# Macaron block on one core: the last tiles' work moved from VectorE to ScalarE and GpSimd, the low expert rows added earlier, one root on ScalarE, the constant row in four parts

### What does this kernel compute?

```python
x = x + 0.5 * ffn(layernorm(x), gate_w, gate_up_w, down_w)
x = x + mamba(layernorm(x), W_in, W_conv, ..., ln_gamma, ln_beta, W_out, b_out)
x = x + 0.5 * ffn(layernorm(x), gate_w, gate_up_w, down_w)

def ffn(h):                                   # 8 experts, F = 512, the best 2 of each token
    topw, sel = top_k(softmax(h @ gate_w.T), 2)
    topw = topw / sum(topw)
    gate, up = split(h @ gate_up_w[e].T)
    out_e = (up * gelu(gate)) @ down_w[e].T
    return sum over the 2 experts of topw * out_e

def mamba(h):                                 # width 128, state N = 16
    x_in, z = split(h @ W_in.T)
    gate = silu(causal_conv4(x_in) + b_conv) * z
    delta = softplus(gate @ W_dt.T + b_dt);  B, C = split(gate @ W_xproj.T)
    s[t] = exp(delta * A) * s[t-1] + delta * B * gate          # for each of 16 states
    y = layernorm(sum_n s * C + h) * ln_gamma + ln_beta
    return y @ W_out.T + b_out
```

### What was edited?

Of the last two tiles of each expert layer (37 and 38), `h_act` is no longer VectorE's: ScalarE copies the up product from PSUM to SBUF (`up_copy`) and GpSimd multiplies it by gelu, between its scatters. The `y_copy` of the last four tiles (35 to 38) goes to ScalarE. VectorE adds all the pieces of the low rows right behind its own last tile, then the high rows. In the middle, the preparation of weights on VectorE (`setup`) moves from the layer's last tiles to its sixth, that on TensorE ahead of the last down product, and ten of the filling products (`keep_clock`) are left out; the root for group 0 becomes exp(-0.5 ln v) on ScalarE; the Silu table is loaded and group 0's turned rows are copied ahead of out_gate; out_c is made after the statistics of group 0. GpSimd adds the constant row to x group by group behind state 6 of each group's 16 steps.

```diff
...
 PUT_AFTER = RING + TURN_AHEAD + DOWN_AFTER
+GIVEN = 2
+GIVEN_H, GIVEN_Y = NT - GIVEN, NT - GIVEN - DOWN_AFTER
 LEAST_TILES = T * TOPK // P
...
 ACT_ABS_AT, ACT_RELU_AT, ACT_EXP_AT, ACT_LN_AT = 8, 9, 9, 11
-POOL_DELTA_AT, POOL_GATE_AT = 11, 12
+POOL_CONSTANT_AT, POOL_DELTA_AT, POOL_GATE_AT = 6, 11, 12
 ACT_BT_AT, PE_U_AT, ACT_U_AT = 10, 12, 15
...
 assert GU == 2 * FC * D
+assert GIVEN < TAIL and DOWN_AFTER == 2 and HEAD > 0
 assert HEAD + LOOPS * UNROLL == NT - TAIL and UNROLL % RING == 0 and UNROLL % 6 == 0
...
+
+def given(i, start):
+
+    return isinstance(i, int) and i >= start
...
 def within(t):
...
         neg_a = sb("neg_a", [P, N])
+        log_var = sb("log_var", [P, GC])
         turned_out = sb("turned_out", [P, 2 * P])
...
         scaled = sb("scaled", [P, 2, GC, D])
+        up_rows = scaled[:].rearrange("p s c d -> p s (c d)")
         sb_decay = sb("sb_decay", [P, 2, GT])
...
         up_done, hact_done = sem("up_done"), sem("hact_done")
+        up_copied = sem("up_copied")
         down_done, y_ready = sem("down_done"), sem("y_ready")
...
             def add_output(q):
...
                 pool.wait_ge(out_scaled_s, q + 1)
+                pool.wait_ge(cb_added, q + 1)
                 pool.tensor_tensor(x[:, grp(q), :].rearrange("p c d -> p (c d)"),
...
+
+                def h_act(t):
+
+                    slot = t % UNROLL
+                    pool.wait_ge(up_copied, l * GIVEN + t - GIVEN_H + 1)
+                    pool.wait_ge(hact_done, 2 * (t0 + t))
+                    pool.wait_ge(down_done, t0 + t - H_SLOTS + 1)
+                    for i, half in enumerate(HALVES):
+                        pool.wait_ge(gelu_done, 2 * (t0 + t) + i + 1)
+                        pool.tensor_tensor(hact[:, slot % H_SLOTS, half], up_rows[:, (t - GIVEN_H) % 2, half],
+                                           gelu[:, slot % 2, half], ALU.mult).then_inc(hact_done, 1)
...
                         put(t - PUT_AFTER)
+                    if t - PUT_AFTER == GIVEN_Y - 1:
+                        h_act(GIVEN_H)
+                    if t - PUT_AFTER == GIVEN_Y + 1:
+                        h_act(GIVEN_H + 1)
...
             def mamba():
-                rsqrt(1, 0)
                 rsqrt(1, 1)
...
                 pool.wait_ge(xn_ready, 2 * GROUPS)
-                pool.tensor_tensor(x[:], x[:], spread(out_c[:], 1, [P, C, D]), ALU.add).then_inc(cb_added, 1)
-                pool.wait_ge(cb_added, 1)
+
+                def add_constant(q):
+                    rows = x[:, bass.ds(q * GC, GC), :]
+                    pool.tensor_tensor(rows, rows, spread(out_c[:], 1, [P, GC, D]), ALU.add).then_inc(cb_added, 1)
...
                 def add_delta(q):
...
                 def prepare(q, n):
+                    if n == POOL_CONSTANT_AT:
+                        add_constant(q)
                     if n == POOL_DELTA_AT:
...
                     step(GROUPS - 1, n, False)
+                    if n == POOL_CONSTANT_AT:
+                        add_constant(GROUPS - 1)
...
+                def up_copy(t, slot):
+                    act.wait_ge(up_done, t0 + t + 1)
+                    nc.scalar.copy(up_rows[:, t - GIVEN_H, :], ps[:, UP_BANK[slot % 2], :]).then_inc(up_copied, 1)
+
+                def y_copy(t, slot):
+                    r = slot % RING
+                    act.wait_ge(down_done, t0 + t + 1)
+                    act.wait_ge(y_ready, t0 + t)
+                    act.wait_ge(scattered[r], (l * PER_SLOT[r] + t // RING) * 16)
+                    nc.scalar.copy(ysb[:, r, :], ps[:, RESULT_BANK[slot % 2], 0:D]).then_inc(y_ready, 1)
+
                 def step(i, slot, rounds):
...
                     act_gelu(i, slot)
+                    if given(i, GIVEN_H):
+                        up_copy(i, slot)
+                    for lag in lags_of_step(i):
+                        if given(i, GIVEN_Y + lag):
+                            y_copy(i - lag, slot - lag)
                     if within(i + TURN_AHEAD):
...
+
+            def last_copy(l):
+
+                r = (NT - 1) % RING
+                act.wait_ge(down_done, (l + 1) * NT)
+                act.wait_ge(y_ready, (l + 1) * NT - 1)
+                act.wait_ge(scattered[r], ((l + 1) * PER_SLOT[r] - 1) * 16)
+                nc.scalar.copy(ysb[:, r, :], ps[:, RESULT_BANK[(NT - 1) % UNROLL % 2], 0:D]).then_inc(y_ready, 1)
...
             def mamba():
                 def input_silu(q):
...
+                def root(g):
+
+                    act.wait_ge(var_ready, GROUPS + g + 1)
+                    nc.scalar.activation(log_var[:], var_e[:, grp(g)], ACT.Ln).then_inc(act_order, 1)
+                    order[0] += 1
+                    act.wait_ge(act_order, order[0])
+                    nc.scalar.activation(rstd[:, grp(g)], log_var[:], ACT.Exp, scale=-0.5).then_inc(rstd_ready, 1)
+
...
                 nc.scalar.copy(out_w[:], ps[:, SETUP_BANK[1], 0:P]).then_inc(setup_copied, 1)
+                last_copy(0)
+                root(0)
                 act.wait_ge(router_mm, 1)
                 nc.scalar.copy(turned_out[:], ps[:, SETUP_BANK[0], 0:2 * P]).then_inc(router_copied, 1)
+                load_table(ACT.Silu, 0)
+                copy_turned(1, 0)
                 act.wait_ge(router_mm, 2)
                 nc.scalar.copy(out_gate[:], ps[:, SETUP_BANK[1], 0:2 * E]).then_inc(router_copied, 1)
-                load_table(ACT.Silu, 0)
-                copy_turned(1, 0)
                 copy_turned(1, 1)
...
             ffn(1)
+            last_copy(1)
...
             def setup():
                 pe.wait_ge(consts_ready, 1)
+                pe.wait_ge(gelu_done, 2 * NT)
+                pe.wait_ge(xT_ready, NT)
                 for k in range(TAPS):
...
                 tile_steps(pe, step)
+                if l == 0:
+                    setup()
                 down(NT - 1, (NT - 1) % UNROLL)
...
             def mamba():
...
-                setup()
-                keep_clock(10)
                 pe.wait_ge(setup_copied, 3)
...
                 pe.transpose(ps[:, SETUP_BANK[0], P:2 * P], out_c[:], ident).then_inc(router_mm, 1)
+                keep_clock(4)
+                turn_group(1, 0)
                 pe.wait_ge(router_copied, 1)
...
                 m.then_inc(router_mm, 1)
-                keep_clock(4)
-                turn_group(1, 0)
                 convolve(0)
+                pe.wait_ge(router_copied, 2)
                 turn_group(1, 1)
...
                 def step(i, slot, rounds):
...
                         read_expert(i + TURN_AHEAD + 1, slot + TURN_AHEAD + 1)
-                    h_act(i, slot)
+                    if not given(i, GIVEN_H):
+                        h_act(i, slot)
                     for lag in lags_of_step(i):
-                        y_copy(i - lag, slot - lag, rounds(-lag))
+                        if not given(i, GIVEN_Y + lag):
+                            y_copy(i - lag, slot - lag, rounds(-lag))
                     if within(i + TURN_AHEAD):
                         up_weights(i + TURN_AHEAD, slot + TURN_AHEAD)
-                    if l == 0 and isinstance(i, int) and i == NT - TAIL:
+                    if l == 0 and isinstance(i, int) and i == HEAD - 1:
                         setup()
...
                 tile_steps(dve, step)
-                y_copy(NT - 1, (NT - 1) % UNROLL, (NT - 1) // RING)
...
             def add_lo(l, i):
...
-                add_lo(0, 0)
-                add_lo(0, 1)
+                for i in range(len(PIECES[0])):
+                    add_lo(0, i)
                 add_hi(0, 0)
                 add_hi(0, 1)
+                moved_statistics(1)
                 output_constant()
-                moved_statistics(1)
-                add_lo(0, 2)
                 normalise(1, 0)
                 add_hi(0, 2)
-                add_lo(0, 3)
                 moved_statistics(2)
...
                 normalise(1, 1)
-                add_lo(0, 4)
                 moved_statistics(3)
...
             ffn(1)
-            add_lo(1, 0)
             for i in range(len(PIECES[1])):
-                if i + 1 < len(PIECES[1]):
-                    add_lo(1, i + 1)
+                add_lo(1, i)
+            for i in range(len(PIECES[1])):
                 add_hi(1, i)
...
```

### What does the profiler show before the change?

The page is one execution under the profiler, slowest core; times in us unless marked ns, Lnnn a source line. Parts: engine busy times, 40 slices in busy tenths (PEclk is TensorE's granted clock), DMA queues, the critical chain, the costliest instruction groups (busy, mean ns, idle before and its releaser), DMA issues.

```text
span 435.2 us, 10171 instructions
## 1 busy us (share of the span) xinstructions
PE 393.2 (90%) x2678; PEld 306.6 (70%) x2679; DVE 298.3 (69%) x798; ACT 231.1 (53%) x588; POOL 281.6 (65%) x264
## 2 busy tenths in 40 slices
PE   8789999999999799999989989992699999999990
PEld 5349999999999344443433435671499999999990
DVE  4875555555556978998979979889745555555547
ACT  3735444444444258985958958134564444444420
POOL 2147777787744234787787878765477777777431
PEclk9869999999999999999999999997799999999995
DMA  7953111111243005654554444001111111112235
GB/s 247 378 195 92 50 48 41 49 43 45 42 128 108 1 0 170 199 146 145 159 146 151 154 143 149 1 2 49 63 53 51 46 44 44 44 45 47 44 115 179
DMA packets 21599, 41.98 MB, mean 96 GB/s; under 512 B 4605, under 2 KB 6148, under 8 KB 21312
## 3 DMA queue, kind: packets, MB, share of 16 engines
q1 hardware_dynamic: 16576, 32.29, 22.8%
q0 software_dynamic: 4992, 9.32, 8.0%
HBM read 34.12 MB, written 8.39 MB: 98 GB/s over the span
## 4 chain that ended last, share of the span: by engine, by line
PE 63%; DVE 13%; issue 9%; POOL 8%; ACT 4%; DMA 2%; POOLq 0%; DVEq 0%; ACTq 0%
PE ps L936 32%; PE ps L961 16%; POOL shared L579 6%; PE ps L1096 4%; DVE ring_space L1529 3%; PE ps L931 2%; DVE x L1432 1%; DVE stats L1239 1%; DMA xg<-xn_rows,get_i 1%; DVE x L1443 1%; PE ps L862 1%; PE ps L1076 1%; PE ps L1069 1%; PE ps L888 1%; PE ps L1162 1%
## 5 line engine op out<-in xcount | busy, mean ns | idle before, releaser
L936 PE MATMUL ps<-xT,w_now 128*128 128x128 f32 x1248 | 152.6, 275 | 0.9 <-ACT xT L655 0.7
L936 PEld LDWEIGHTS ps<-xT,w_now 128*128 128x128 f32 x1248 | 145.8, 192 | 1.7 <-ACT xT L655 1.2
L1395 DVE TENSOR_TENSOR hidden<-ps,hidden 128x256 f32<-128x256 f32 x156 | 58.9, 419 | 87.0 <-PE ps L936 87.0
L530 POOL DMA_INDIRECT expert_rows<-ysb,put_i x78 | 84.1, 1078 | 43.5 <-DVE ysb L1403 36.4
L672 ACT ACTIVATE hidden<-ps 128x256 f32<-128x256 f32 x156 | 51.4, 381 | 110.3 <-PE ps L936 110.2
L522 POOL DMA_INDIRECT xg<-xn_rows,get_i x78 | 80.2, 1028 | 41.2 <-PE ps L931 14.0
L961 PE MATMUL ps<-w_down,hidden 128*128 x624 | 82.1, 275 | 0.0
L579 POOL TENSOR_TENSOR shared<-ring_space,w_now 128x512 f32<-128x512 f32 x48 | 62.0, 1302 | 23.5 <-DVE ring_space L1529 15.1
L961 PEld LDWEIGHTS ps<-w_down,hidden 128*128 128x128 f32 x624 | 75.7, 192 | 0.1
L1096 PE MATMUL ps<-shared,consts 128*128 128x512 f32 x128 | 66.9, 627 | 6.4 <-POOL shared L579 6.3
L665 ACT COPY w_now<-w_gate_up 128x512 f32 x78 | 48.1, 620 | 7.0 <-issue 7.0
(11 more groups left out here) (184 smaller groups left out, 426.0 us busy)
## 6 DMA issues: line engine op xcount, KB each, us to landing
w_now<-c_rows SPq DMA_DIRECT2D x48, 256.0 KB, 3.2
w_gate_up<-in_experts SPq DMA_DIRECT2D x8, 512.0 KB, 8.3
shared<-c_rows SPq DMA_DIRECT2D x16, 256.0 KB, 3.5
xn_rows<-xn SPq DMA_DIRECT2D x8, 256.0 KB, 4.1
w_down<-in_experts SPq DMA_DIRECT2D x1, 2048.0 KB, 11.4
ring_space<-expert_rows SPq DMA_DIRECT2D x2, 1024.0 KB, 5.3
xg<-xn_rows,get_i POOLq DMA_INDIRECT x78, 2.7
expert_rows<-ysb,put_i POOLq DMA_INDIRECT x78, 2.4
```

The costliest lines, as they stand in the source:

```text
L530: pool.indirect_dma_start(out=y_dram[l], in_=ysb[:, t % RING, :], in_offset=None, out_offset=bass.IndirectOffsetOnAxis(ap=put_i[:, t:t + 1 ...
L936: m = pe.matmul(ps[:, bank, f * P:(f + 1) * P], w_now[:, slot % W_SLOTS, first + f * P:first + (f + 1) * P], xT[:, slot % X_SLOTS, :], sta ...
L1395: dve.tensor_tensor(hact[:, slot % H_SLOTS, half], ps[:, UP_BANK[slot % 2], half], gelu[:, slot % 2, half], ALU.mult).then_inc(hact_done, 1)
```

### What were the times without the change?

| what | value |
|---|---|
| median of three runs | 437.67 us (436.55 to 440.35) |
| the profiled execution | 437.01 us, span 435.2 us, granted TensorE clock 0.966 |
| busy: PE, DVE, ACT, POOL | 393.2, 298.3, 231.1, 281.6 us |
| chain that ended last, by engine | PE 63%, DVE 13%, issue 9%, POOL 8%, ACT 4% |
| load of a ScalarE function table (ACT_TABLE_LOAD), each | 1.28 us |
| load of the 1 MB of lo_rows, issue to landing | 5.3 us (issued at 124.8 and at 411.5) |
| load of hi_rows, issue to landing | 2.1 to 4.4 us, median 3.7 |
| store of a piece of the output, issue to landing | 2.0 to 3.2 us, median 2.4 |
| VectorE after the scans' start: delta (L1491), then gate x delta (L1493), both 128 x 512 | 2.14 us, then 0.69 us |

### What did the forecast say?

TensorE was taken to set the tile loops, left alone, and VectorE the end. End -2.0, middle -1.8, delta -0.8 and scans +0.8 summed to -3.8 us: 433.8 us, 8 times in 10 between 430.8 and 437.3.

### Faster or slower?

The edit cost 1.0% of the run time.

The changed kernel took 443.33 us (median of 4 runs, 439.61 to 445.02) against 437.91 us of the kernel before (4 runs, 436.55 to 440.35); the ratio is 1.0101, with a 95% interval of 1.0062 to 1.0141. It is slower by about 1%, where 433.8 us had been forecast. The profiled execution, the fastest of the four, took 439.61 us (span 437.8 us, granted TensorE clock 0.958). Busy time barely moved: PE 395.6, DVE 293.7, ACT 238.6, POOL 286.2 us.

What follows compares the result with a forecast made beforehand.

Steps and rivals of the forecast that it cites:

- The end: End of the kernel, where VectorE sets the time: low adds fit ahead of the first high rows; 2.0 us won.
- the relay: ScalarE's and GpSimd's work ahead of the scatter of tile 35: makes the high rows' loads 0.5 to 1 us later.
- The middle: Between group 0's statistics and group 1's rows: low adds leave the path, root goes to ScalarE; 1.8 us won.
- The delta without a neighbour: VectorE's delta, formerly beside GpSimd's constant add: 1.4 us come free, of which 0.8 us counted.
- the wait for the third and fourth convolution: Behind VectorE's delta: ScalarE must wait for these convolutions, so only 0.8 of the 1.4 us freed counts.
- The constant's four adds: In the scans, GpSimd's adds of about 1.2 us each: 0.2 to 0.4 us each stay, 0.8 us lost in all.
- The strongest case for a loss: GpSimd's adds stall the scan loop their whole 4.8 us, and table loads take most of the middle's gain: 439 us.
- the two table loads: In the middle, for the root on ScalarE, 1.28 us each: gain 0.7 us with two, 2.9 with none.

### Why was the prediction wrong?

The prediction had 3.8 us won and 433.8 us (437.67 less 3.8, rounded down); the kernel became slower (443.33 us against 437.91, ratio 1.0101). The main cause is that two pieces of work were given to engines which could not do them in time. The root of group 0's variance, now on ScalarE, had to wait for the last tile and for two table loads, and TensorE, idle meanwhile, came back at a lower clock. GpSimd's product of tile 37 stood still while VectorE added the low rows, and held up the scatter of tile 35, for which the final loads of the high rows wait. With one table for Ln and Exp loaded ahead, and nothing else altered, the kernel took 435.97 us (ratio 0.9934); with the products alone back on VectorE it took 438.08 us (0.9986); with both, and ten more filling products (matmuls without use that keep TensorE busy), 434.29 us (0.9929).

1. *The end: VectorE done with the low rows early, high loads 0.5 to 1 us later, 2.0 us won.* The first half held: VectorE had all 16 low adds done at 422.85 us, and waited 6.90 us for high rows. The delay was the step that failed: the relay, in which ScalarE copies the up product and GpSimd multiplies it by gelu ahead of the scatter of tile 35, was to cost 0.5 to 1 us. The high loads came 3.3 us later behind the scatter of tile 34 (8.32 instead of 4.98 us), and the end was 1.2 us longer (18.79 instead of 17.56 us; 19.44 in a second profile). Of the 3.3 us, 2.3 are GpSimd's product: 3.73 us beside the low adds, 1.41 us when these were made to wait for it. Another 0.7 us is the scatter of tile 35, which landed 3.05 instead of 2.31 us after it was issued. This varies between executions and is not the relay's: with the relay kept and more filling products it landed after 2.32 us, with the products on VectorE after 3.33. With the products on VectorE the end took 16.29 us, so the early low adds without the relay are worth 1.3 us, where the prediction had 2.0 with the relay's price already taken off.

2. *The price of the relay came from a GpSimd without neighbours.* The rows before the change held the warning, and the prediction used it elsewhere: VectorE's delta took 2.14 us beside GpSimd's constant add, 0.69 alone. The same pair of engines meets in the relay. In the changed kernel the first half of tile 37's product (128 x 256) took 3.03 us in the first layer and 3.04 in the second, the other six halves 0.72 to 0.76. When the low adds were made to start behind that product, tile 38's product met them, kept its 1.42 us, and VectorE's adds grew by 1.41 us. The Trainium skill, "SBUF — State Buffer", section "SBUF: two separate sides", says that a VectorE instruction with two SBUF inputs and a GpSimd instruction that reads SBUF lock each other out for a whole instruction, the first to start holding the ports. The traces agree that the two exclude each other, 3.04 instead of 0.72 us the one way and 5.69 instead of 4.28 us for the 16 adds the other. But the waiting did not end with one instruction: GpSimd stood still for some 2.3 us, through several adds of 0.34 us each, and one add through both halves of a product. What decides the turn between two instructions is not shown.

3. *The middle: the low adds off the path and the root on ScalarE, 1.8 us won, 0.7 with two table loads.* Without the low adds the statistics did come 2.5 us earlier: group 0's variance was ready 7.7 us behind the scatter of tile 34, not 10.1 (133.24 to 140.91, 133.61 to 143.74). But the root then took 5.5 us, to 146.44, instead of 1.2: ScalarE first copied the last tile (its down product waits for GpSimd's second product, behind the blocked first) and could begin only at 143.42, and Ln and Exp each loaded a table, 1.28 us each. Behind the scatter of tile 34 the root ended after 11.3 us before, 13.2 in the changed kernel, 11.2 with the products back on VectorE, 10.5 with one table and 9.1 with both and the filling products; so the blocked product costs the root about 2 us here and the loads about 2.7. The prediction had priced the two loads at 1.1 us below its mean (2.2 us between two loads and none, where two take 2.56), had not counted the blocked product and had left out what follows in TensorE.

4. *What was not in the sum at all is TensorE's clock.* TensorE sat idle 3.46 us ahead of group 0's turning (1.19 us before); the granted clock then read 0.76 to 0.81 in one profile, as means over 4 us, and 0.50, the 1.2 GHz level, for 4 us in another (1.00 is 2.4 GHz). The first convolution took 5.15 and 6.59 us instead of 3.70. With the tables out of the way (0.77 us idle) or with ten filling products more (1.30 us idle) the clock stayed at 1.00 there and it took 3.70. The filling products alone brought the kernel to 440.38 us (ratio 1.0043), although in its one profile a group of scans took back the gain of the convolution (see below). That is also why the one table brought more than its 2.6 us of loads: the middle was 145.4 us with it, 148.2 and 151.0 in the two profiles without. The change left out ten filling products, and the prediction gave that no price.

5. *The tables.* The Trainium skill, "ScalarE: Activation LUTs", section "Table sets: the hidden batching unit", says that Ln followed by Exp needs one load, as one set holds both. In the changed kernel that set was not the one loaded: the trace shows a load ahead of the Exp that makes neg_a, one ahead of Ln and one ahead of the root's Exp. With that set loaded by hand the trace agrees: one load serves all three, and Ln follows the copy ahead of it without a load between (143.25 and 143.41).

6. *The delta without a neighbour: 1.4 us shorter, of which 0.8 counts.* VectorE's delta product, which stands ahead of the first scan, took 0.69 instead of 2.14 us. TensorE's turn of group 1 was 2.05 us late, the first scan only 0.56 (168.75 against 168.19), but the third again 2.01 (175.17 against 173.16): ahead of it VectorE waited 0.82 us for TensorE's work behind the fourth convolution. So the wait for the third and fourth convolution, which the prediction named, had by then taken back the whole gain and not only 0.6 us of it. By the 17th scan the delay was 1.38 us; that these 0.6 us come from the delta is not shown.

7. *The constant's four adds: 0.8 us lost.* They cost nothing: the scans of the last three groups took 28.18, 28.06 and 24.62 us against 28.22, 28.12 and 24.63 before, and the first group lost its time ahead of its add. Each add takes 1.25 to 1.27 us where GpSimd sat idle 0.89 us, and GpSimd catches up in the next state.

The strongest case for a loss that was named, a stall of the scans by these adds, did not occur; the two table loads that it set beside it did.

Executions also differ among themselves, and again it is TensorE's clock. In five of the seven profiles of kernels with the change one of the two middle groups of scans took 29.2 to 29.4 us instead of 28.1 to 28.2. In those five, and not in the other two, the granted clock read 0.50 to 0.70 over some 4 us early in that group, ahead of its constant add, and VectorE waited for TensorE behind it. That accounts for 1.2 of the 2.8 us by which the changed kernel's two profiles differ in the middle, the first convolution for 1.4. Why the clock fell there in some executions only stays open.

### What carries over to other kernels?

Work moved to a free engine is priced beside what its neighbours will do at that moment: here GpSimd's 1.4 us became 3.7 because the same change let VectorE stream SBUF adds just then, and a scatter that the final loads waited for stood behind it in the queue. A small activation on ScalarE can bring table loads with it (here two of 1.28 us for results of 0.2 us each), so two functions should come from one set that is loaded where nobody waits. Where a step on the path becomes longer, see what TensorE does meanwhile, and price the first matmuls behind it at the lower clock too (here 5.15 to 6.67 us instead of 3.70).

### What did the runs show of the hardware?

VectorE's adds and GpSimd's products, both with SBUF inputs, did not run at once but took turns. In the changed kernel back-to-back VectorE adds kept GpSimd out for the whole rest of their row (3.04 us for an instruction of 0.72). With the low adds started later, GpSimd's next product got in in the middle of the row, and one add took 1.74 us instead of 0.34.

A TensorE pause of 3.46 us was followed by a convolution at 1.4 to 1.8 times its duration (5.15, 6.59 and 6.67 us); with pauses of 0.77, 1.19 and 1.30 us it ran at the full clock, with one of 2.20 us (products on VectorE) it took 5.75 us. The length of the pause alone does not decide: among the scans the granted clock read 0.50 to 0.70 in five profiles behind pauses of about 0.5 us, and 1.00 behind like ones in the other two and in the kernel before.
